# Transposes and scores for two items at a time, and a two-bank ring for projections

### Which function is being tuned?

```python
x = x + attn(cond(x, itok, W, b, lora_As, lora_Bs), Wq, Wk, Wv, Wo, bo)   # 8 batches x 128 tokens x 512
x = x + ffn(polyval(coeffs, x), gate_w, gate_b, w1, b1, w2, b2)          # 2 of 3 experts per batch

# attn: 32 query heads in 8 groups of 4, head size 128
q = rope((x @ Wq)); k = rope((x @ Wk)); v = x @ Wv
scores = einsum('bgrtd,bgsd->bgrts', q, k) * D ** -0.5   # causal mask
probs = softmax(scores)
out = einsum('bgrts,bgsd->bgrtd', probs, v)
return out.reshape(B, T, H * D) @ Wo + bo
```

### What was edited?

The scores get banks 2 and 3 and the transposed weights banks 4 and 5: the first halves of the queries (64 keys) of an item are in one part of its bank, the second halves behind them, and item m uses the bank m % 2. Up to step 58, even steps transpose items n-2 and n-1 and score items n and n+1, and odd steps do neither; from step 59 on it is one item per step again. The ring for pieces has two banks, 0 and 1. The waits of TensorE on `s_pT_lo` and `s_masked` go back two items instead of one.

```diff
-RING = 4
+RING = 2
+
+SINGLE = 58
...
-        S_BANK, PT_BANK, PV_BANK, Y_BANK = range(4, 8)
+        PV_BANK, Y_BANK = 6, 7
         H_BANKS, G_BANK = (2, 3), 2
-        TURN_BANKS, DOWN_BANKS = (PT_BANK, S_BANK), (PV_BANK, Y_BANK)
+        TURN_BANKS, DOWN_BANKS = (5, 4), (PV_BANK, Y_BANK)
+        S_BANKS, PT_BANKS = (2, 3), (4, 5)
+
+        def stretch(banks, m, th):
+            return bank(banks[m % 2], th * P, (2 * th + 1) * P)
...
-                    act.copy(pT_hi[0:H64, 0:P], bank(PT_BANK, 0, P)[0:H64])
-                    act.copy(pT_hi[0:H64, P:2 * P], bank(PT_BANK, 0, P)[H64:P])
-                    act.copy(pT_hi[:, 2 * P:4 * P], bank(PT_BANK, P, 3 * P)).then_inc(s_pT_hi, 1)
+                    first, last = (stretch(PT_BANKS, n - 2, th) for th in range(2))
+                    act.copy(pT_hi[0:H64, 0:P], first[0:H64])
+                    act.copy(pT_hi[0:H64, P:2 * P], first[H64:P])
+                    act.copy(pT_hi[:, 2 * P:4 * P], last).then_inc(s_pT_hi, 1)
...
             def probs_transposes(m):
 
                 pe.wait_ge(s_probs, m + 1)
-                if m > 0:
-                    pe.wait_ge(s_pT_lo, m)
-                to = bank(PT_BANK)
-                pe.transpose(to[:, 0:P], probs[m % 2][:, 0:P], ident[:])
+                if m > 1:
+                    pe.wait_ge(s_pT_lo, m - 1)
+                pe.transpose(stretch(PT_BANKS, m, 0), probs[m % 2][:, 0:P], ident[:])
                 for pair in range(2):
-                    at = score_cols(pair, 1)
-                    ins = pe.transpose(to[:, at], probs[m % 2][:, at], ident[:])
+                    ins = pe.transpose(stretch(PT_BANKS, m, 1)[:, pair * P:(pair + 1) * P],
+                                       probs[m % 2][:, score_cols(pair, 1)], ident[:])
                 ins.then_inc(s_PT, 1)
...
-                if m > 0:
-                    pe.wait_ge(s_masked, m)
+                if m > 1:
+                    pe.wait_ge(s_masked, m - 1)
                 keys = rotated("K", c, 0)[:, t * P:(t + 1) * P]
                 for pair in range(2):
                     for th in range(2):
-                        ins = pe.matmul(bank(S_BANK)[:, score_cols(pair, th)], query_block(c, pair, t, th),
+                        n = (th + 1) * H64
+                        ins = pe.matmul(stretch(S_BANKS, m, th)[:, pair * n:(pair + 1) * n], query_block(c, pair, t, th),
                                         keys[:, 0:(th + 1) * H64], start=True, stop=True)
...
             for n in range(FIRST, LAST):
-                if live(n - 2):
-                    probs_transposes(n - 2)
-                if live(n):
-                    scores(n)
+                if n % 2 == 0 and n <= SINGLE:
+                    turned, scored = (n - 2, n - 1), (n, n + 1) if n < SINGLE else (n,)
+                else:
+                    turned, scored = (n - 2,) if n > SINGLE + 1 else (), (n,) if n > SINGLE else ()
+                for m in turned:
+                    if live(m):
+                        probs_transposes(m)
+                for m in scored:
+                    if live(m):
+                        scores(m)
                 for kind, x_, r in pieces_at(n):
```

More of the change, by code:

```diff
@@ L1049, in _ @@
                     dve.wait_ge(s_pT_hi, n - 1)
+                    first, last = (stretch(PT_BANKS, n - 2, th) for th in range(2))
                     for pair in range(2):
                         at = slice(pair * P, (pair + 1) * P)
-                        dve.tensor_tensor(pT_lo[0:H64, at], bank(PT_BANK, 0, P)[pair * H64:(pair + 1) * H64],
+                        dve.tensor_tensor(pT_lo[0:H64, at], first[pair * H64:(pair + 1) * H64],
                                           pT_hi[0:H64, at].bitcast(F32), ALU.subtract)
-                    dve.tensor_tensor(pT_lo[:, 2 * P:4 * P], bank(PT_BANK, P, 3 * P), pT_hi[:, 2 * P:4 * P].bitcast(F32),
+                    dve.tensor_tensor(pT_lo[:, 2 * P:4 * P], last, pT_hi[:, 2 * P:4 * P].bitcast(F32),
                                       ALU.subtract).then_inc(s_pT_lo, 1)
@@ L1063, in _ @@
                         m = mask[:, th * H64:(2 * th + 1) * H64]
-                        ins = dve.tensor_tensor(half_of(probs[q], th), half_of(bank(S_BANK), th),
+                        ins = dve.tensor_tensor(half_of(probs[q], th), stretch(S_BANKS, n, th).rearrange("p (pair s) -> p pair s", pair=2),
                                                 m.unsqueeze(1).to_broadcast([P, 2, (th + 1) * H64]), ALU.add)
```

### Where does the old version spend its time?

How to read it: one execution, slowest core, us unless ns; L and a number is a source line. 1 busy time by engine, 2 the same in 40 slices (tenths; PEclk the granted TensorE clock), 3 DMA queues, 4 the chain that set the end, 5 groups by cost and what they waited for, 6 DMA issues and landing times.

```text
span 726.7 us, 12226 instructions
## 1 busy us (share of the span) xinstructions
PE 709.3 (98%) x3663; PEld 595.6 (82%) x3663; DVE 423.4 (58%) x974; ACT 458.5 (63%) x1250; POOL 514.5 (71%) x495
## 2 busy tenths in 40 slices
PE   8999999999999999999999999999999999898997
PEld 6788888888888888888888888888878877686785
DVE  4734555555555565465555567776557666987533
ACT  4756566566666766766566757777576747864642
POOL 4788789668777987795568548776998755923625
PEclk9999999999999999999999999999999999999999
DMA  8625012102222222221101111122233231300001
GB/s 258 172 59 182 0 31 74 44 21 67 60 74 60 86 73 83 64 73 45 30 29 45 58 30 43 59 70 63 59 88 132 85 88 44 130 2 30 30 15 44
DMA packets 52177, 49.07 MB, mean 68 GB/s; under 512 B 4418, under 2 KB 38610, under 8 KB 52114
## 3 DMA queue, kind: packets, MB, share of 16 engines
q1 hardware_dynamic: 50850, 46.39, 21.6%
q10 hardware_dynamic: 752, 1.12, 0.5%
q0 software_dynamic: 512, 0.79, 0.4%
HBM read 45.93 MB, written 2.10 MB: 66 GB/s over the span
## 4 chain that ended last, share of the span: by engine, by line
PE 86%; DVE 5%; ACT 3%; POOL 3%; issue 2%; ACTq 1%; DMA 0%; POOLq 0%; DVEq 0%
PE psum L1295 21%; PE psum L1296 21%; PE psum L1297 21%; PE psum L1437 7%; PE psum L1510 3%; PE psum L1511 3%; PE psum L1512 3%; PE psum L1423 2%; PE psum L1420 1%; POOL rot_s L1223 1%; PE psum L1344 1%; PE psum L1538 1%; PE psum L1347 1%; PE psum L1348 1%; POOL QT L1229 1%
## 5 line engine op out<-in xcount | busy, mean ns | idle before, releaser
L733 ACT ACTIVATE probs<-probs,neg_max 128x64 f32<-128x64 f32 (+1 forms) x256 | 93.0, 364 | 136.0 <-DVE neg_max L1072 136.0
L1193 POOL TENSOR_TENSOR W_lo<-raw,W_hi 128x512 fp32r<-128x512 f32 x132 | 170.9, 1316 | 5.0 <-ACT W_hi L576 5.0
L1271 POOL TENSOR_TENSOR probs<-probs,row_inv 128x128 f32<-128x128 f32 (+1 forms) x128 | 62.2, 508 | 133.5 <-DVE row_inv L895 133.5
L1295 PE MATMUL psum<-hT_hi,W_hi 128*128 128x512 f32 x320 | 130.0, 406 | 0.0
L1297 PE MATMUL psum<-hT_hi,W_lo 128*128 128x512 f32 x320 | 125.3, 391 | 0.0
L1296 PE MATMUL psum<-hT_lo,W_hi 128*128 128x512 f32 x320 | 125.1, 391 | 0.0
L1223 POOL TENSOR_TENSOR rot_s<-rot_s,tables 128x512 f32<-128x512 f32 x80 | 103.3, 1291 | 2.5 <-ACT rot_s L618 2.1
L1295 PE MATMUL psum<-W_hi,oT_hi 128*128 128x512 f32 x256 | 101.2, 395 | 3.9 <-DVE oT_lo L1044 3.8
L1296 PE MATMUL psum<-W_lo,oT_hi 128*128 128x512 f32 x256 | 100.1, 391 | 0.0
L1297 PE MATMUL psum<-W_hi,oT_lo 128*128 128x512 f32 x256 | 99.7, 390 | 0.0
L1037 DVE TENSOR_TENSOR acc<-psum,acc 128x512 f32<-128x512 f32 x64 | 43.9, 687 | 81.7 <-PE psum L1297 81.6
(11 more groups left out here) (219 smaller groups left out, 1513.6 us busy)
## 6 DMA issues: line engine op xcount, KB each, us to landing
raw<-in_L_attn_Wq SPq DMA_DIRECT2D x48, 256.0 KB, 2.8
raw<-in_L_attn_Wo SPq DMA_DIRECT2D x48, 256.0 KB, 2.8
raw<-in_L_ffn_w SPq DMA_DIRECT2D x20, 256.0 KB, 2.8
raw<-in_L_attn_Wk SPq DMA_DIRECT2D x12, 256.0 KB, 2.6
raw<-in_L_attn_Wv SPq DMA_DIRECT2D x12, 256.0 KB, 2.8
acc<-in_x SPq DMA_DIRECT2D x4, 512.0 KB, 5.3
out<-acc SPq DMA_DIRECT2D x8, 256.0 KB, 2.0
b_bc<-in_L_ffn_b SPq DMA_DIRECT2D x2, 768.0 KB, 5.6
```

The lines of the kernel that those rows point to most:

```text
L733: ins = act.activation(part, part, ACT.Exp, bias=neg_max[:, col:col + 1], accum_out=row_sum[:, col:col + 1])
L1193: pool.tensor_tensor(packed_view(lo, kind), split_view(raw_of(i), kind), packed_view(hi.bitcast(F32), kind), ALU.subtract).then_inc(s_lo, 1)
L1271: ins = pool.tensor_tensor(part, part, inv[:, :, th:th + 1].to_broadcast([P, 2, (th + 1) * H64]), ALU.mult)
L1295: pe.matmul(to, s_h, m_h, start=first and i == 0, stop=False)
```

### How long did it take before?

| what | before |
| --- | --- |
| median of 3 runs | 731.93 us (730.78 to 732.21) |
| profiled execution's own time | 728.4 us |
| its span | 726.7 us |
| DVE busy | 423.4 us (58%) |
| ACT busy | 458.5 us (63%) |
| POOL busy | 514.5 us (71%) |
| granted TensorE clock, mean | 0.998 |

### Did it help?

Run time went up by 6.3%.

| | before | after |
| --- | --- | --- |
| median | 731.36 us (729.02 to 732.21, 4 runs) | 777.74 us (776.27 to 778.23, 4 runs) |
| span of the profiled execution | 726.7 us | 776.5 us |
| granted TensorE clock, mean | 0.998 | 0.982 |

The changed kernel takes 1.0634 times the time of before (95% interval 1.0602 to 1.0667), 46 us more: slower as forecast, but above the range of 748 to 772 us.

A forecast was written before the change was run, and what follows sets the result against it. The prediction took TensorE, busy 98% of the span, to bound the kernel. It summed 731.9 + 22.7 (waits for `V_lo`) + 9 (three-piece steps) - 2.6 (pairing) = 761 us, with a range of 748 to 772 us.

The forecast's parts named there:

- TensorE has no slack, so each new wait counts in full: On TensorE, busy 98% of the span: a cheaper order pays in full, and so does every new wait.
- Odd steps wait for VectorE's `V_lo`, 1.4 us, 16 times, 22.7 us: Steps 1 and 3 mod 8: the second piece needs a V piece's bank, freed by `V_lo`; 1.4 us, 16 times, 22.7 us.
- Four steps with three pieces wait for ScalarE's swap, 9 us: Steps 47, 50, 53, 55: the third piece waits for rope and swap of the first in its step; together 9 us.
- Pairing saves 0.08 us per pair, 2.6 us: TensorE's transposes and scores: pipeline entered and left once per two items, saving 0.08 us x 32 pairs, 2.6 us.
- The second item's weights come just in time: Transposes at even steps: GpSimd finishes the weights at 346.55, before the odd step ends at 347.5; no wait.
- The strongest rival: Odd steps: ScalarE and VectorE reach `V_lo` 1.4 us sooner, only the saving stays, 729 us; faster by over 0.2%: 3%.

### Why was the prediction right in direction and wrong in size?

The changed kernel is slower because its ring for projection pieces has two banks instead of four. **With the ring cut to two banks and nothing else changed, the kernel took 761.3 us against 729.1 beside it: 32 us of the 46 us.** The rest comes from the pairing. Odd steps no longer open with a block of transposes and scores, and that block had covered most of the ring's wait: eight steps lost 1.65 us without pairing and 3.2 us with it, seven times, which makes some 11 us. Some 5 us more were lost in the four steps with three pieces, where the clock fell further behind the waits (0.50 to 0.60 over the next 6 us behind three of them, against 0.77, 0.67 and 1.00 without pairing).

- **TensorE has no slack, so each new wait counts in full.** Right. Its busy share fell from 98% to 93%, and idle time grew by 39 us.
- **Odd steps wait for VectorE's `V_lo`, 1.4 us, 16 times, 22.7 us.** The mechanism and the wait were right: the trace has 1.43 us, nearly each time. With the V pieces split in their own step these waits vanished and the kernel took 758.3 us instead of 777.7. That the sum came out is luck, as two errors cancel: there were 14 such waits and not 16, as steps 1 and 59 have none, but each made its step 1.6 to 1.7 us longer and not 1.4, since the restart costs too. 14 x 1.66 = 23.2 us.
- **Four steps with three pieces wait for ScalarE's swap, 9 us.** This is the term that failed. In steps 47, 50, 53 and 55 the third piece does wait for the swap of the first in its own step, but the ten steps from 46 to 56 lost 25.3 us, of which some 22 us are theirs and not 9. Forcing just these four waits on the kernel before made it 24.5 us slower. Two things were missed. First, I took the end of the swap, 6.6 us after the step's start, from a quiet step; it ended 8.4 us after the start in step 47, as ScalarE still worked on the polynomial of the second half of the model, and 10.8 us in step 53, as ScalarE waited for weights to land and rounded them first. The trace of before could have told this: the swap ended 9.5 and 12.4 us after the start of these two steps there. The waits were 5.23, 1.64, 5.36 and 2.99 us, 15.2 us, which is 6 us more than forecast. Second, TensorE's clock was granted at 0.50 to 0.60 in the 6 us behind three of them, where I had priced a wait by its length alone; that, with four restarts, is the other 7 us.
- **Pairing saves 0.08 us per pair, 2.6 us.** Too high: the pipeline is left once instead of twice, but the double block itself takes 2.36 us, 0.08 us more than two single ones. In pairs without a wait the step time fell by 0.04 us, 1.2 us in 32 pairs.
- **The second item's weights come just in time.** Right, but for two waits of 1.22 and 0.51 us near the start of the loop, which I had no term for; with a wait for a swap and the restarts there the first steps lost some 3 us more than the other terms tell. In the middle the weights are 2.6 us early, as the stall before them gives them time.

Put together with the sizes that the runs showed, 731.4 + 23.2 + 22 + 3 - 1.2 is 778.4 us, against 777.7 measured. The sizes come from two profiled executions whose spans differ by 49.8 us, and add up to 47.0; 1.6 us of the difference lies behind step 64 of the loop, the rest is in small amounts. The strongest rival, that VectorE would reach `V_lo` earlier without the transposes ahead, was wrong: its chain starts when the product with V of the step before ends, block or no block. It ended 4.17 us after the step's start before the change and 4.16 us after it.

Left open: a ring of three banks beside the paired blocks. The Trainium skill, "PSUM — Partial Sum Buffer", section "PSUM bank collisions raise a hardware error", says that two engines may not use one bank in the same partitions at once; no run here shows it. Packing scores and weights closer, to win the third bank, would so need further waits between the engines, and it was not tried. Also open is what sets how far the clock falls behind a wait. Length alone doesn't: it was 0.72 behind a wait of 1.73 us in one run and 1.00 behind one of 3.32 us in another.

### What carries over to other kernels?

Before banks are taken from a ring for some other double buffer, go through the list of pieces and ask for each what frees the piece that now lies in its bank, and in which step; a piece freed one step late is fine at a depth of four and stops TensorE at two. Moving work out of a step also takes away the cover it gave to the waits in that step. Read the time of a release from the very step that waits for it: a chain timed in a quiet step was 1.8 and 4.2 us too short in two busy ones, and four long waits cost half as much again by the clock behind them.

### What did the hardware show that I had not expected?

- A wait of TensorE costs more than the profile puts down for it: 0.18 us shown cost 0.40 us of start-to-start time, 1.43 us shown cost 1.66 us, so some 0.23 us for each, at both lengths. 0.16 us of it is the way in which the profile shows a product: for 0.39 us, though the next can start after 0.23. With a ring of two alone, 28 waits that look like 5.6 us in the view of waits made up some 12 us.
- After the waits for a swap of 2.99 to 5.98 us the granted clock was 0.50 to 0.77 over the next 6 us in thirteen cases and 1.00 in one, behind 3.32 us. At 0.50, 512-column products started 0.43 us apart instead of 0.23. Four waits of 15.8 us in all cost 24.0 us of step time.
- Sixteen score products of two items in a row take 1.70 us, 0.06 us more than two groups of eight (0.82 us each): these small products gain nothing from being put together.
